# Value projections moved between the first row maxima, and a reordered front

### What does this kernel compute?

```
def _L0_attn_ref(x, W_Q, W_K, W_V, W_O):
    ...
    q = (x @ W_Q.T).reshape(Bsz, Sl, HEAD_DIM, HEADS)
    k = (x @ W_K.T).reshape(Bsz, Sl, HEAD_DIM, KV)
    v = (x @ W_V.T).reshape(Bsz, Sl, HEAD_DIM, KV)
    q = compute_rope(q)
    k = compute_rope(k)
    ...
    w = jax.nn.softmax(scores, axis=-1)
    ctx = jnp.einsum('bkgst,btdk->bkgsd', w, v)
    ...
xn = _layernorm(x, axis=-1)
s = _L0_attn_ref(xn, ...)
g = _silu(_L0_ffn_ref(xn, ...))
x = x + s * g
```

### Which lines change?

Five things change. The value projections leave the front: cut in 32 pieces of three products, they are put between the 26 first row maxima, into banks 4 to 7, and the scores wait for their evictions instead of the second maximum. The next block is turned between the query and the key products of a block, and a block's products wait for each half of it by itself. The low half of the weights is computed on VectorE instead of GpSimd, and ScalarE puts half of the second scaling behind the first block's eviction. The rotations of blocks 2 and 3 (`rotate`) are computed on GpSimd. The loads of groups 1 to 3 wait until those of group 0 have landed.

```diff
--- before.py
+++ after.py
@@ -197,7 +197,7 @@
     OUTS = m.OUTS = 3 * NPART
-    V_BANK = (0, 1, 2, 3)
+    V_BANK = (4, 5, 6, 7)
     TURN_BANK = (0, 2, 2, 0)
     Q_AT = {HI: slice(0, 2), LO: slice(2, 3)}
     K_AT = {LO: slice(0, 1), HI: slice(1, 3)}
@@ -241,30 +241,37 @@
             nc.gpsimd.tensor_tensor(part[:, tb % 2, u, 1, :], rot[:, u, :], part[:, tb % 2, u, 0, :],
                                     ALU.subtract).then_inc(part_lo, 1)
-    def rope(dve, tb):
+    def rope_q(dve, tb):
         pos = slice((tb % (S // BLK)) * BLK, (tb % (S // BLK) + 1) * BLK)
         if tb == 0:
             dve.wait_ge(tab_in, 64)
         if tb >= 1:
-            dve.wait_ge(rot_ready, 3 * tb)
+            dve.wait_ge(rot_ready, 3 * tb - 1)
         dve.wait_ge(q_ps, tb + 1)
         nc.vector.tensor_tensor(prod[:, 0, :], bank[4][:], cos[:, pos], ALU.mult).then_inc(prod_q, 1)
         nc.vector.tensor_tensor(prod[:, 1, :], bank[5][:], sin[:, pos], ALU.mult).then_inc(prod_q, 1)
         nc.vector.tensor_tensor(prod[:, 2, :], bank[5][:], cos[:, pos], ALU.mult).then_inc(prod_q, 1)
         nc.vector.tensor_tensor(prod[:, 3, :], bank[4][:], sin[:, pos], ALU.mult).then_inc(prod_q, 1)
+    def rope_k(dve, tb):
+        pos = slice((tb % (S // BLK)) * BLK, (tb % (S // BLK) + 1) * BLK)
+        if tb >= 1:
+            dve.wait_ge(rot_ready, 3 * tb)
         dve.wait_ge(k_ps, tb + 1)
         nc.vector.tensor_tensor(prod[:, 4, :], bank[6][:], cosk[:, pos], ALU.mult).then_inc(prod_k, 1)
         nc.vector.tensor_tensor(prod[:, 5, :], bank[7][:], sink[:, pos], ALU.mult).then_inc(prod_k, 1)
+    def rotate(eng, tb):
         if tb >= 1:
-            dve.wait_ge(part_lo, 3 * tb)
-        dve.wait_ge(prod_q, 4 * tb + 4)
-        nc.vector.tensor_tensor(rot[:, 0, :], prod[:, 0, :], prod[:, 1, :], ALU.subtract).then_inc(rot_ready, 1)
-        nc.vector.tensor_tensor(rot[:, 1, :], prod[:, 2, :], prod[:, 3, :], ALU.add).then_inc(rot_ready, 1)
-        dve.wait_ge(prod_k, 2 * tb + 2)
-        nc.vector.tensor_tensor(rot[:, 2, :], prod[:, 4, :], prod[:, 5, :], ALU.add).then_inc(rot_ready, 1)
+            eng.wait_ge(part_lo, 3 * tb)
+        eng.wait_ge(prod_q, 4 * tb + 4)
+        eng.tensor_tensor(rot[:, 0, :], prod[:, 0, :], prod[:, 1, :], ALU.subtract).then_inc(rot_ready, 1)
+        eng.tensor_tensor(rot[:, 1, :], prod[:, 2, :], prod[:, 3, :], ALU.add).then_inc(rot_ready, 1)
+        eng.wait_ge(prod_k, 2 * tb + 2)
+        eng.tensor_tensor(rot[:, 2, :], prod[:, 4, :], prod[:, 5, :], ALU.add).then_inc(rot_ready, 1)
@@ -293,26 +300,25 @@
                 nc.scalar.activation(m.xTh[:, kc, g * BLK:(g + 1) * BLK], bank[TURN_BANK[g] + kc][:],
                                      ACT.Copy).then_inc(xt_hi, 1)
-        def scale(g):
+        def scale(g, first=0, end=TPB):
             act.wait_ge(shift_ready, g + 1)
             if g >= 2:
                 act.wait_ge(xt_ps, KC * (g - 1))
-            for i in range(TPB):
+            for i in range(first, end):
                 n = g * TPB + i
                 nc.scalar.activation(xn[:, g % 2, i, :], m.x[:, n, :], ACT.Identity, bias=shift[:, n:n + 1],
                                      scale=m.rstd0[:, n:n + 1]).then_inc(xn_ready, 1)
         scale(0)
-        scale(1)
+        scale(1, 0, TPB // 2)
         take_xt(0)
+        scale(1, TPB // 2, TPB)
         take_xt(1)
         scale(2)
         scale(3)
-        take_v(act, 0)
         cut(act, 0)
         take_xt(2)
-        take_v(act, 1)
         cut(act, 1)
         take_xt(3)
         for i in range(2):
@@ -320,8 +326,6 @@
         act.wait_ge(ones_ready, NQK)
         m.load_qk(act, 0, (1,))
         cut(act, 2)
-        take_v(act, 2)
-        take_v(act, 3)
         cut(act, 3)
     def project_gpsimd(pool):
@@ -339,13 +343,14 @@
         for i in range(NQK - 1):
             nc.gpsimd.memset(m.KS[i][:].bitcast(F32), 1.0).then_inc(ones_ready, 1)
         inverse(0)
-        pool.wait_ge(wh_ready, 1)
-        nc.gpsimd.tensor_tensor(wl[:], wraw[:], wh[:], ALU.subtract).then_inc(w_ready, 1)
         inverse(1)
         inverse(2)
         inverse(3)
         nc.gpsimd.memset(m.KS[NQK - 1][:].bitcast(F32), 1.0).then_inc(ones_ready, 1)
-        for tb in range(NB):
+        for tb in range(NB // 2):
+            low_parts(pool, tb)
+        for tb in range(NB // 2, NB):
+            rotate(pool, tb)
             low_parts(pool, tb)
     def project_vector(dve):
@@ -371,16 +376,24 @@
         statistics(0)
         statistics(1)
+        dve.wait_ge(wh_ready, 1)
+        nc.vector.tensor_tensor(wl[:], wraw[:], wh[:], ALU.subtract).then_inc(w_ready, 1)
         low(0)
         statistics(2)
         low(1)
         statistics(3)
-        rope(dve, 0)
-        rope(dve, 1)
+        rope_q(dve, 0)
+        rope_k(dve, 0)
+        rotate(dve, 0)
+        rope_q(dve, 1)
         low(2)
+        rope_k(dve, 1)
+        rotate(dve, 1)
+        rope_q(dve, 2)
         low(3)
-        rope(dve, 2)
-        rope(dve, 3)
+        rope_k(dve, 2)
+        rope_q(dve, 3)
+        rope_k(dve, 3)
     def project_tensor(pe):
         pe.wait_ge(id_in, 16)
@@ -393,51 +406,53 @@
                     pe.wait_ge(xt_lo, KC + kc + 1)
                 if g == 3:
-                    pe.wait_ge(v_out, (kc + 1) * TPB)
+                    pe.wait_ge(xt_lo, kc + 1)
                 for i in range(TPB):
                     mm = nc.tensor.transpose(bank[TURN_BANK[g] + kc][:, i * P:(i + 1) * P], xn[:, g % 2, i, kc * P:(kc + 1) * P],
                                              m.ident[:])
                 mm.then_inc(xt_ps, 1)
-        def project_qk(tb):
+        def project_qk(tb, cols_of):
             cols = slice(tb * BLK, (tb + 1) * BLK)
-            pe.wait_ge(xt_lo, KC * (tb + 1))
             if tb == 0:
                 pe.wait_ge(w_ready, 1)
-            for j in range(4):
+            for j in cols_of:
                 if tb >= 1 and j == 0:
                     pe.wait_ge(prod_q, 4 * tb)
                 if tb >= 1 and j == 2:
                     pe.wait_ge(prod_k, 2 * tb)
-                mm = three(nc, bank[4 + j][:], [(wh[:, kc, j * P:(j + 1) * P], wl[:, kc, j * P:(j + 1) * P],
-                                                 m.xTh[:, kc, cols], m.xTl[:, kc, cols]) for kc in range(KC)])
+                for kc in range(KC):
+                    if j == 0:
+                        pe.wait_ge(xt_lo, KC * tb + kc + 1)
+                    w = slice(j * P, (j + 1) * P)
+                    mm = three(nc, bank[4 + j][:], [(wh[:, kc, w], wl[:, kc, w], m.xTh[:, kc, cols], m.xTl[:, kc, cols])],
+                               start=kc == 0, stop=kc == KC - 1)
                 if j == 1:
                     mm.then_inc(q_ps, 1)
                 if j == 3:
                     mm.then_inc(k_ps, 1)
         turn(0)
-        turn(1)
-        project_qk(0)
-        project_v(pe, 0)
-        project_qk(1)
-        turn(2)
-        project_v(pe, 1)
-        turn(3)
-        project_qk(2)
-        project_qk(3)
-        project_v(pe, 2)
-        project_v(pe, 3)
...
+        for tb in range(NB):
+            project_qk(tb, (0, 1))
+            if tb + 1 < NB:
+                turn(tb + 1)
+            project_qk(tb, (2, 3))
+    def project_v(pe, half):
+        n, kc = divmod(half, KC)
+        tb, i = divmod(n, TPB)
+        if half == 0:
+            pe.wait_ge(prod_q, 4 * NB)
+            pe.wait_ge(prod_k, 2 * NB)
+        tok = slice(n * P, (n + 1) * P)
+        mm = three(nc, bank[V_BANK[tb]][:, i * P:(i + 1) * P],
+                   [(m.xTh[:, kc, tok], m.xTl[:, kc, tok], wh[:, kc, 4 * P:], wl[:, kc, 4 * P:])],
+                   start=kc == 0, stop=kc == KC - 1)
+        if i == TPB - 1 and kc == KC - 1:
+            mm.then_inc(v_ps, 1)
+    m.take_v, m.project_v = take_v, project_v
@@ -589,6 +604,7 @@
             sp.wait_ge(m.part_out[i], 16 * m.OUTS)
         sp.wait_ge(m.ones_ready, NQK)
         load_qk(sp, 0, (0,))
+        sp.wait_ge(qk_in[0], 16 * m.LOADS)
         for n in range(1, NQK):
             load_qk(sp, n)
         for tb in range(NB // 2, NB):
@@ -659,7 +675,11 @@
     def attend_scalar(act):
         m.project_scalar(act)
+        m.take_v(act, 0)
+        m.take_v(act, 1)
         place_max(act, 0)
+        m.take_v(act, 2)
+        m.take_v(act, 3)
         for n in range(NG):
             if n == 2 or n >= 5 and n % 4 == 1:
@@ -757,9 +777,6 @@
                 pe.wait_ge(qk_in[n % NQK], 16 * m.LOADS * (n // NQK + 1))
             if k >= 2 and h == 0:
                 pe.wait_ge(max_done, k - 1)
-            if k == 1 and h == 0:
-                pe.wait_ge(m.v_out, NT)
             st, g = divmod(i, G)
             mm = nc.tensor.matmul(MX[k % 2][h][:], QS[n % NQK][rows(g, NROW), st * P:(st + 1) * P],
                                   KS[n % NQK][rows(g, NROW), h * BLK:(h + 1) * BLK], start=True, stop=True)
@@ -773,8 +790,7 @@
                 pe.wait_ge(m_in, 16 * G * (n + 1))
             if n == 0 and t == 0 and i == 0:
```

(8 more changed lines are left out.)

### What does the profiler show before the change?

The page is one execution under the profiler, slowest core; times in us unless marked ns, Lnnn a source line. Parts: engine busy times, 40 slices in busy tenths (PEclk is TensorE's granted clock), DMA queues, the critical chain, the costliest instruction groups (busy, mean ns, idle before and its releaser), DMA issues. The chain is left out here.

```text
span 883.5 us, 18013 instructions
## 1 busy us (share of the span) xinstructions
PE 800.2 (91%) x6632; PEld 521.3 (59%) x6632; DVE 686.3 (78%) x1027; ACT 524.1 (59%) x959; POOL 352.6 (40%) x292
## 2 busy tenths in 40 slices
PE   3999999999999999999999999998659978999995
PEld 2863333333333333332368888887558877999884
DVE  4789899999899999995147666577997795555477
ACT  4420788888678888885864334452757633666452
POOL 5430355435553564368210000013784771444300
PEclk9985799999799999996999999999695989999998
DMA  6597023222122223100039000000105223344342
GB/s 234 186 224 264 2 45 58 57 62 55 24 55 54 57 56 57 34 16 16 14 92 236 1 1 11 3 1 1 60 5 228 78 94 77 118 128 122 118 153 72
DMA packets 59510, 69.97 MB, mean 79 GB/s; under 512 B 24768, under 2 KB 46400, under 8 KB 59040
## 3 DMA queue, kind: packets, MB, share of 16 engines
q1 hardware_dynamic: 55272, 58.30, 24.5%
q0 software_dynamic: 3408, 9.38, 3.0%
q10 hardware_dynamic: 744, 1.15, 0.4%
HBM read 40.07 MB, written 26.62 MB: 75 GB/s over the span
## 5 line engine op out<-in xcount | busy, mean ns | idle before, releaser
L680 ACT ACTIVATE probs_t<-psum 128x512 f32<-128x512 f32 x512 | 271.7, 601 | 105.8 <-PE psum L780 103.9
L694 DVE TENSOR_REDUCE row_max<-psum 128x1 f32<-128x1024 f32 x256 | 298.1, 1216 | 11.2 <-PE psum L764 10.9
L621 POOL TENSOR_TENSOR lut_sum<-lut_sum,lut_tmp 128x1080 f32<-128x1080 f32 x60 | 151.8, 2529 | 164.8 <-DVE lut_tmp L719 164.1
L764 PE MATMUL psum<-KS,QS 48*128 48x512 f32 x512 | 191.5, 478 | 18.9 <-DVE row_max L694 18.2
L780 PE MATMUL psum<-QS,KS 50*128 50x512 f32 x512 | 198.1, 481 | 1.0 <-ACT probs_t L680 1.0
L780 PEld LDWEIGHTS psum<-QS,KS 50*128 50x128 f32 x512 | 84.7, 194 | 139.5 <-ACT probs_t L680 128.8
L792 PE MATMUL psum<-probs_t,VS 128*32 128x512 f32 x1024 | 143.2, 633 | 1.0
L764 PEld LDWEIGHTS psum<-KS,QS 48*128 48x128 f32 x512 | 83.4, 203 | 74.5 <-DVE row_max L694 69.1
L2307 POOL DMA_INDIRECT y_rows<-y_slot,ids x39 | 37.4, 959 | 60.8 <-ACT y_slot L2366 60.5
L719 DVE TENSOR_SCALAR lut_tmp<-lut_idx,lut 128x1080 f32<-128x1080 int32 x60 | 48.8, 814 | 10.1 <-POOL lut_sum L621 10.1
L1177 POOL TENSOR_TENSOR rstd<-var_eps,minus_half 128x4 f32<-128x4 f32 x8 | 8.3, 1043 | 100.4 <-DVE var_eps L1172 100.4
(11 more groups left out here) (306 smaller groups left out, 1802.1 us busy)
## 6 DMA issues: line engine op xcount, KB each, us to landing
KS<-k_rows SPq DMA_DIRECT2D x31, 192.0 KB, 4.5
QS<-q_rows SPq DMA_DIRECT2D x31, 192.0 KB, 4.8
x_rows<-zero_rows SPq DMA_DIRECT2D x1, 4992.0 KB, 17.7
x_slot<-x_rows SPq DMA_DIRECT2D x39, 128.0 KB
m_raw<-experts_w SPq DMA_DIRECT2D x2, 2432.0 KB, 12.5
q_rows<-part SPq DMA_DIRECT2D x8, 512.0 KB, 8.7
y_token<-y_rows SPq DMA_DIRECT2D x8, 512.0 KB, 7.5
x_tok<-x SPq DMA_DIRECT2D x4, 512.0 KB, 8.2
```

What stands on the lines that cost most here:

```text
L621: nc.gpsimd.tensor_tensor(wsum[:, c % 2, :], wsum[:, c % 2, :], wtmp[:, slot % 2, :], ALU.add).then_inc(lut_add, 1)
L680: nc.scalar.activation(pt[:, k % NPT, :], ring(k)[:], ACT.Exp, scale=float(E) ** -0.5).then_inc(p_ready, 1)
L694: nc.vector.tensor_reduce(mx[:, n % 2, col:col + 1], m.psum[:, 2 * (k % 2):2 * (k % 2) + 2, :], AX_XY, ALU.max).then_inc(max_done, 1)
L764: mm = nc.tensor.matmul(MX[k % 2][h][:], QS[n % NQK][rows(g, NROW), st * P:(st + 1) * P], KS[n % NQK][rows(g, NROW), h * BLK:(h + 1) * BLK ...
```

### How fast was the old version?

| what | before |
|---|---|
| time, median of 3 runs (us) | 879.84 (877.69 to 885.13) |
| the profiled execution: its time / its span (us) | 885.33 / 883.5 |
| PE busy, share of the span | 800.2 us, 91% |
| DVE busy | 686.3 us, 78% |
| ACT busy | 524.1 us, 59% |
| POOL busy | 352.6 us, 40% |
| granted TensorE clock, mean | 0.928 |

### What happened to the run time?

The kernel now needs 2.1% more time.

The changed kernel takes 898.70 us (median of 10 runs, 895.03 to 904.24) against 879.68 us before (877.69 to 885.13): 19.0 us more, a ratio of 1.021 with a 95% interval of 1.0178 to 1.0242. One further run, at 907.99 us, lay over 1.5% above the fastest and is not in the median.

A forecast was written before the change was run, and what follows sets the result against it. It took the start of the 26 leading row maxima as the bound ahead of the attention, with loads binding that start; minus 9.5 us (earlier start) and minus 1.5 us (higher clock) made minus 11 us from 879.84: 869 us, range 862 to 877.

The forecast's parts named there:

- The way to the other side: Row maxima: clock stays at 0.50, value products lengthen the sweep by 11 us, 882 us; slower by over 1%: chance 0.05.
- If this brings the 2.4 GHz level, the gap goes: Row maxima: value products fill TensorE, removing the 0.18 us gap per pair and speeding the first scores: minus 1.5 us.
- 10.8 us for them: Ahead of the row maxima: all 10.8 us of value projections were to leave this stretch.
- The first maximum begins near 46.7 us, minus 9.5 us: Front: the first row maximum begins near 46.7 us instead of 56.22 us, saving 9.5 us.
- near 15 us: Front: block 0's products start near 15 us instead of 18.49 us, its eviction no longer behind the whole second scaling.
- near 42 us: Front: with one block turning during each block's 5.57 us of products, the last block should end near 42 us.
- near 41 us: Front: block 1's rows stored and the first load issued near 41 us, against 46.42 us before.
- the 5 us estimated: Front, ahead of the first maximum: the first load takes an estimated 5 us from issue until it lands.

### Why was the prediction wrong?

The prediction was 869 us, 11 us faster; the kernel became 19.0 us slower. The way to the other side that it named (the clock stays low and the value products stretch the row maxima) is what happened, but it was priced at 11 us more for the maxima and 882 us in all, and slower by over 1% had a chance of 0.05. The maxima grew by 20.6 us.

**The main cause.** TensorE runs at 1.2 GHz through the first 26 row maxima, and the value products put between them space the maxima by 2.62 us (two pieces of three products each) and 1.98 us (one piece), where they were 1.27 us apart before. The 26 maxima take 53.2 us instead of 32.6 us. With only the value projections moved, in the kernel before, the time was 901.0 against 879.7 us. With the whole change but all value products in one run ahead of the maxima, right behind the last key product, it was 882.8 against 879.5 us, and the 26 maxima took 32.5 us. So putting the value products between the maxima makes 16 of the 19 us. The other 3 us belong to the rest of the change and to the value products of two blocks, which stood further forward before, if to anything: in that kernel the first maximum starts 3.35 us later than before, but the ratio of 1.0029 (0.9998 to 1.0060) can't be told from 1. With the value products left out altogether, and so less work, it was 880.6 against 879.5 us.

**"If this brings the 2.4 GHz level, the gap goes": the step that failed.** The sum took it that a TensorE filled with value products would be granted the high clock: minus 1.5 us, and nothing for the products themselves. The changed kernel shows TensorE busy for 11.00 of 11.00 us from 64 to 75 us at a granted clock of 0.50, and the clock stays there until about 116 us. In place of minus 1.5 us and nothing, the step cost 20.6 us. The Trainium skill, TensorE: Matmul & The Clock Gate, Part 1, says that "the default state is throttled, and activity releases the throttle". The front agrees: dense 128x512 products went from 0.43 to 0.23 us apart some 3 us after they began (27.66 to 30.8 us). The maxima don't, if busy time as the profile counts it is taken for activity. There the measurement decides: these narrow products with their weight loads, and those of 48 rows, left the clock where it was for 50 us.

**The clock at the start of the maxima.** It fell in the 3.85 us that TensorE waited for the first load. That is not the root either: with TensorE kept busy by 18 unused products up to the first maximum, the first four maxima ran at 1.00 and took 4.74 us, then the clock fell within 5 us and the time was 894.0 us. What the filled gap gave back is 4.7 us of 19.0 by the medians and 1.7 us by the traces.

**The price of the value products outside of the maxima.** The prediction counted 10.8 us for them, as they stood before, at the high clock. All of them right behind the last key product took 10.7 us, and the kernel 882.8 us; the same products after an idle stretch of 1.5 us lost the clock 2.3 us into them and took 18.6 us, and the kernel 897.0 us. One of the four executions of the latter took 886.3 us, with a mean granted clock of 0.933 where the other three had 0.917 to 0.921, so the clock was probably not lost each time.

**"The first maximum begins near 46.7 us, minus 9.5 us": mis-sized.** It begins at 52.95 us, minus 3.3 us. Block 0 did begin at 15.48 us, as forecast (near 15 us). But block 3's products ended at 47.8 us, not near 42 us, and the load of the first rows was issued at 46.10 us, not near 41 us. It landed at 51.5 us, which is 5.4 us for the 5 us estimated. The forecast had no term for three things that the trace shows: block 0's first products run at the low clock (12 products in 5.2 us), VectorE then has the low half of block 1 and the statistics of a later block ahead of the query products of block 0 (25.13 us, before 23.53 us), and TensorE idles 3.22 us for them. In the kernel before with nothing but the value projections moved, the load was issued at 41.91 us and the first maximum began at 50.76 us: against the old order of the front, the new one delays the load by 4.2 us. In five traces with the new order the load was issued between 44.57 and 46.82 us, so some 3 to 5 us is what can be said. Which part of the new order makes the delay is open. Taking the query products first on VectorE moved them to 21.07 us and left the load at 46.37 us, about 4 us behind the last of the stores, which now followed each other in the queue without a break.

**The size that the other side was given.** It put the longer maxima at 11 us and didn't say how. Its own terms give more: 32 pieces of three products of 0.22 us are 21.1 us, and the idle time of TensorE in the maxima before, 0.95 of 11 us, could have hidden 2.8 us of it, which leaves some 18 us. Measured, a maximum with one piece takes 1.98 us and one with two pieces 2.62 us, against 1.27 us before. The second piece costs 0.64 us, three products of 0.21 us; the first costs 0.71 us. Among the 26 maxima seven are followed by two pieces and seventeen by one: 7 x 1.35 + 17 x 0.71 = 21.5 us, and 20.6 us are measured.

**The balance.** The first maximum is 3.3 us earlier and the 26 maxima take 20.6 us more; the scores then wait for the last value eviction (105.75 to 106.54 us), and from the last of the 26 maxima to the first exponential it is 1.3 us instead of 0.2 us. The first exponential is 18.5 us later, and the median 19.0 us.

### What carries over to other kernels?

Idle time of TensorE beside a slower engine is worth what it is at the clock granted there: read PEclk in that stretch, price the moved products at that clock with the changes of shape between them, and don't count on them to raise it. Add up the whole of the moved work and take the idle time from it; where the work is larger, the rest is the loss. Products that are cheap behind a dense run at 2.4 GHz took 1.7 times as long behind a short idle stretch, so leave them attached to the dense run. And a transfer that gates a stage is moved by the chain of its stores, not by the engine that starts earliest.

### What did the runs show of the hardware?

TensorE busy at 100% held 0.50 for more than 50 us in the changed kernel and for 16 us with value products alone (128x128, 0.21 us apart), while 18 products of 128x512 and, in another kernel, the value products entered without a gap held 1.00 (4.2 us, and 10.7 us at 0.11 us apart). The two kernels with the value products ahead differ in their banks, in the idle stretch of 1.5 us and in their start by 2.1 us; that the stretch, and not the banks, made the difference is the likely reading, not a shown one, and the clock fell only 2.3 us after the stretch had ended. It fits that in the other kernels, too, the clock fell where TensorE had just been idle in part: before at 59 us, after 2 us in which it was busy for 1.16 us; with the value products ahead without a gap at 63.4 us, after 3 us with 1.87 us busy; with TensorE kept busy up to the maxima at 56.3 us, after idle stretches of no more than 0.6 us. But idle time doesn't always do it: after the same 3.2 us of idle ahead of block 1 the clock was at 0.50 in the changed kernel (28 to 30 us) and at 1.00 in the one without value products, whose front is the same.

The attention, whose code no run changed (the one without values weighs constants there), took between 347.0 and 355.8 us from its first exponential to its last, with dips of the granted clock to between 0.57 and 0.92 over 20 us that lie elsewhere from trace to trace: two profiled executions can hide half of a 19 us difference.
